# Four GpSimd operations of each message chunk written into VectorE's program

## The chip, the cores and the metric

The kernel runs on one core of a Trainium2 chip. The metric is the device time of one execution in microseconds; it was taken three times for the kernel before. Engine names are those of the profile: PE (TensorE), DVE (VectorE), ACT (ScalarE), POOL (GpSimd), SP (the queue that only issues transfers here).

## What is computed

A graph of 100,000 nodes with 64 features and 50,000 edges, sorted by destination, goes through two residual blocks. The first is layer norm, ReLU and three graph-convolution layers. The second is layer norm, ReLU and a hyperbolic graph attention over 8 relations and 4 heads. The part that matters here is the end of the second block:

```
msg_t = sum over r of (edge type == r) * h_t[src] @ rel_weight[r]   # (E, 4 heads, 64)
msg_h = exp_map_zero(msg_t)
w     = alpha * lam
num   = segment_sum(w[..., None] * msg_h, dst)
den   = segment_sum(w, dst) + EPS
mid   = project_to_ball(num / den[..., None])
agg_t = mean(log_map_zero(mid), axis=1)       # mean over the 4 heads
x     = x + exp_map_zero(agg_t)
```

## The kernel before

The 50,000 edges are laid on 128 partitions by 392 slots (`SC`), and each partition's slots are cut into 49 chunks (`NCH`) of `C` = 8. Several stages run one after the other: index preparation and gathers, dense layers over all nodes, three graph-convolution layers over the chunks, an attention stage that computes scores, and last the **message stage**, which the change is in. Each engine has its own program, written out by hand; order on an engine is the order of the code, and engines meet only at semaphores. The loops of the message stage go over pairs of chunks (`i`) and the two buffers of a pair (`s`), so chunk `t` is `2*i + s`.

In the message stage PE transposes source rows, makes relation masks (line 820) and multiplies the masked rows by the relation weights (line 841) into PSUM. ACT copies the products and their squares out (`raw_out`, lines 890 and 891), copies the masks (line 883), and evaluates square roots, tanh and logarithms. DVE's turn `t` (`message_dve`, `turn`) interleaves three parts of three different chunks:

- Part A, chunk `t`: sums of squares (L997), the factors, the scaling of 8 x 4 x 64 products by them (L1096, into `prod`), then the running sum over the chunk's 8 slots. That is 16 `scalar_tensor_tensor` instructions (L1123; 128 and 136 columns in turn), each of which takes the slot before. Their results are in `aggs[s]`, one of two buffers (`xd` and `small` in the trace's names). ACT squares them (L921), DVE sums the squares (L1143).
- Part B, chunk `t - 1`: the denominators and the logarithm factor `kb[6]` (L1100, L1102) and, at the end of the turn, the last addition of two heads' halves into `upd` (L1147).
- Part C, chunk `t - 2`: the final factor `kc[1]` (L1073), one for each slot.

Between these steps DVE also makes the masked operands of the next chunks, eight a turn (L968, `masked`).

POOL does four arithmetic operations for each chunk. `weigh` multiplies the 4 heads of the running sums by `kb[6]` (L494, 2048 columns) and adds heads 2 and 3 to heads 0 and 1 (L498, 1024 columns). It waits for `mid`, which DVE raises after the first slot of the running sum, since that slot still reads the other buffer's last slot unweighed. `update` multiplies `upd` by the final factor (L481, 512 columns) and adds the residual row `selfr` (L485, 512 columns) into `o1`. Then `scatter` copies the chunk's 8 columns of indices (L1257) and issues 8 indirect transfers of `o1` into `out` (L468). DVE's L1147 waits for `weighed`, POOL's for `factor`, the loads of `selfr`, and for the scatter that used the same `o1` buffer before.

SP loads sources and residual rows and stores the sums. Its order in a turn is `load_sources`, `load_x1` (which waits for the output `o` of chunk `t - 2`), `store_sums` (which waits for the running sums of chunk `t`).

The last turns stand outside the loop. Chunk 48 closes the running sum, its head sums are fetched by one indirect transfer (L519), added (L1135), and turns 49 and 50 finish parts B and C of what is left.

Of the kernel before, what the change touches and what calls it, by code (L numbers as in the profile page):

```python
# [1 line left out]

# [7 lines left out]
ALU = mybir.AluOpType  # L31
# [3 lines left out]
P = 128  # L35
N, E, D, R, H = 100000, 50000, 64, 8, 4
C = 8
# [3 lines left out]
NCH = SC // C  # L41
# [17 lines left out]
def build(nc, x, src, dst, etype, w, b, rel_weight, attn_vec, out):  # L59
    with ExitStack() as ctx:  # L60
# [177 lines left out]
        s_x1 = [sem(f"message_x1_loaded{s}") for s in range(2)]  # L238
        sm = {}
        for name in ("step", "ohc", "oh_ps", "oh", "mask_ps", "mask", "sources", "xm", "raw", "rawsb", "squares", "log",  # L240
                     "norms", "tanh_in", "tanh", "ln", "scaled", "agg", "aggsq", "upd", "updsq", "mid",
                     "factored", "weighed", "factor", "rescaled", "idx_head", "o", "chain_end", "carry"):
            sm[name] = sem("msg_" + name)


# [200 lines left out]
        def attention_pool(pool, gather_pass, stage):  # L446
            for s in range(2):
                pool.wait_ge(s_ust[s], dmas(2, NCH // 2 + 1 - s, s))

            def free(i, s):  # L450
                if isinstance(i, int) and i == 0:
                    return [(sems_layer["used"], 3 * NCH)]
                return [(sa["used"], 2 * i + s - 1), (sa["ps_t"], 2 * i + s - 1), (s_hst[s], 16 * i)]

            gather_pass(4, row_of_src, table[3], D, ROWS - 1, free, reverse=True, ring=rows64)
            for s in range(2):
                pool.wait_ge(s_rows[s], used(5, 0, s) * (16 * C))

            def scatter(i, s):
                k = 2 * i + s  # L460
                if not (isinstance(i, int) and i == 0):
                    pool.wait_ge(s_out[s], i * (16 * C))
                stage(idx_out, k, s)
                pool.wait_ge(sm["o"], k + 1)
                pool.wait_ge(s_idxr, 7 * NCH + k + 1)
                pool.sem_inc(s_turn, 1)  # L466
                for c in range(C):
                    pool.indirect_dma_start(out=out[:, :],  # L468
                                            out_offset=bass.IndirectOffsetOnAxis(ap=idxr[:, s, c:c + 1], axis=0),
                                            in_=o1[:, s, c, :], in_offset=None, bounds_check=N - 1,  # L470
                                            oob_is_err=False).then_inc(s_out[s], 16)

            def update(i, s):

                t = 2 * i + s
                pool.wait_ge(sm["factor"], t + 1)
                pool.wait_ge(s_x1[s], 16 * (i + 1))
                if not (isinstance(i, int) and i == 0):
                    pool.wait_ge(s_out[s], i * (16 * C))  # L479
                pool.sem_inc(s_turn, 1)  # L480
                nc.gpsimd.tensor_tensor(upd, upd, bc(kc[1].rearrange("p (c k) -> p c k", k=1), [P, C, D]), ALU.mult) \  # L481
                    .then_inc(sm["rescaled"], 1)
                pool.wait_ge(sm["rescaled"], t + 1)
                pool.sem_inc(s_turn, 1)  # L484
                nc.gpsimd.tensor_tensor(o1[:, s, :, :], upd, selfr[:, s, :, 0:D], ALU.add).then_inc(sm["o"], 1)  # L485

            def weigh(i, s):

                t = 2 * i + s
                pool.wait_ge(sm["mid"], t + 1)  # L490
                pool.wait_ge(s_sums[s], 16 * (i + 1))
                pool.sem_inc(s_turn, 1)
                by_head = aggs[s][:, :, 0:H * D].rearrange("p c (h o) -> p c h o", o=D)
                nc.gpsimd.tensor_tensor(by_head, by_head, bc(kb[6].rearrange("p (c h k) -> p c h k", h=H, k=1), [P, C, H, D]),  # L494
                                        ALU.mult).then_inc(sm["factored"], 1)
                pool.wait_ge(sm["factored"], t + 1)
                pool.sem_inc(s_turn, 1)
                nc.gpsimd.tensor_tensor(aggs[s][:, :, 0:2 * D], aggs[s][:, :, 0:2 * D], aggs[s][:, :, 2 * D:4 * D], ALU.add) \  # L498
                    .then_inc(sm["weighed"], 1)

            weigh(0, 0)
            update(0, 0)
            weigh(0, 1)
            scatter(0, 0)
            update(0, 1)
            weigh(1, 0)
            scatter(0, 1)
            with pool.Fori(1, NCH // 2 - 1) as i:
                for s in range(2):
                    update(i, s)  # L510
                    weigh(i + s, 1 - s)
                    scatter(i, s)
            update(NCH // 2 - 1, 0)
            weigh(NCH // 2 - 1, 1)

            for s in range(2):
                pool.wait_ge(s_sums[s], 16 * (NCH // 2 + 1 - s))
            pool.wait_ge(sm["idx_head"], 1)
            pool.indirect_dma_start(out=headsum[:], out_offset=None, in_=msums[:, :],  # L519
                                    in_offset=bass.IndirectOffsetOnAxis(ap=idx_head[:, 0:1], axis=0),  # L520
                                    bounds_check=SLOTS - 1, oob_is_err=False).then_inc(s_headsum, 16)
            scatter(NCH // 2 - 1, 0)
            update(NCH // 2 - 1, 1)
            weigh(NCH // 2, 0)
            scatter(NCH // 2 - 1, 1)
            update(NCH // 2, 0)
            scatter(NCH // 2, 0)
            for s in range(2):
                pool.wait_ge(s_out[s], (NCH // 2 + 1 - s) * 16 * C)  # L529
# [428 lines left out]
        def message_dve(dve):  # L958
# [31 lines left out]
            def turn(i, s, t, stages="ABC", ahead=2, first=False, last_chunk=False):  # L990
# [79 lines left out]
                    a2 = done(V.tensor_tensor(heads(ka[3]), heads(thA), factor(t), ALU.mult))  # L1070
                if Cc:
                    done.wait(c1)
                    V.tensor_tensor(kc[1], kc[0], thC, ALU.mult).then_inc(sm["factor"], 1)  # L1073
                if A:
                    done.wait(a1)
                    a1 = done(V.tensor_scalar(ka[0], ka[0], -1.0, 1.0, ALU.mult, ALU.add))
# [14 lines left out]
                if A:  # L1091
                    done.wait(a1)
                    a1 = done(V.tensor_tensor(ka[2], ka[1], ka[3], ALU.mult))
                    V.tensor_tensor(prod[:, :, H * D:H * D + H], heads(ka[1]), heads(tA), ALU.mult)
                    done.wait(a1)
                    V.tensor_tensor(by_head(prod), by_head(rawsb), over_features(ka[2]), ALU.mult).then_inc(sm["scaled"], 1)  # L1096
                if B:

                    dve.wait_ge(sm["ln"], t + 1)
                    b1 = done(V.tensor_tensor(kb[6], logs[:, CH:2 * CH], logs[:, 2 * CH:3 * CH], ALU.subtract))  # L1100
                    done.wait(b1)
                    ins = V.scalar_tensor_tensor(kb[6], kb[6], 0.5 / H, kb[4], ALU.mult, ALU.mult)  # L1102
                    if A:
                        done(ins)
                    else:
                        ins.then_inc(sm["mid"], 1)
                if A:
                    dve.wait_ge(sm["scaled"], t + 1)
                    if not (isinstance(i, int) and i == 0):
# [4 lines left out]
                    for c in range(n):  # L1114
                        for half in range(2):
                            q = parts[half]
                            if marks[half]:
                                done.wait(marks[half])
                            if c == 0 and first:
                                ins = V.tensor_copy(mine[:, 0, q], prod[:, 0, q])  # L1120
                            else:
                                before = other[:, C - 1, q] if c == 0 else mine[:, c - 1, q]
                                ins = V.scalar_tensor_tensor(mine[:, c, q], before, cont[:, bass.ds(t * C + c, 1)],  # L1123
                                                             prod[:, c, q], ALU.mult, ALU.add)
                            if c == 0 and half == 1 and B:

                                done.wait(done(ins))
                                dve.sem_inc(sm["mid"], 1)
                            elif c < n - 1 or half == 0:
                                marks[half] = done(ins)  # L1130
                    if last_chunk:
                        ins.then_inc(sm["chain_end"], 1)
# [2 lines left out]
                        V.tensor_tensor(mine[:, C - 1, :], headsum[:], bank[0][:, 0:MW], ALU.add).then_inc(sm["agg"], 1)  # L1135
                    else:
                        ins.then_inc(sm["agg"], 1)
                if ahead == 2:
                    for c in range(3):
                        masked(t + 2, c)  # L1140
                if A:
                    dve.wait_ge(sm["aggsq"], t + 1)
                    a1 = done(V.tensor_reduce(ka[4], sqa.rearrange("p c (h o) -> p (c h) o", o=D), AX.X, ALU.add))  # L1143
                if B:

                    dve.wait_ge(sm["weighed"], t)
                    V.tensor_tensor(upd, other[:, :, 0:D], other[:, :, D:2 * D], ALU.add).then_inc(sm["upd"], 1)  # L1147
                if A:
                    done.wait(a1)
# [803 lines left out]
```

## Time and profile before

| What | Value |
|---|---|
| runs of the kernel before | 5298.89, 5303.53, 5307.24 us (median 5303.53) |
| span of the profiled execution | 5302.1 us, 58405 instructions |
| DVE busy | 3502.1 us, 66% of the span |
| POOL busy | 3448.2 us, 65% |
| PE busy | 2992.7 us, 56% |
| ACT busy | 2315.6 us, 44% |
| message stage | about 3769 to 5302 us of the span |

The shares are means over stages that have different limits; only the message stage is changed. The profiled execution has no time beside its span; the span lies 1.4 us under the median of the runs. A busy time is from the start of an instruction to its end, so time in which an instruction has begun but is held up counts as busy.

### The profile page before, as it was taken

How to read it: one execution, taken by the hardware profiler on the slowest of the kernel's cores; microseconds unless marked ns; L12 is line 12 of the kernel's file. 1: busy time of each engine (PE TensorE's matmuls, PEld its weight loads, DVE VectorE, ACT ScalarE, POOL GpSimd, SP SyncE). 2: the span in 40 equal slices, each digit the busy share in tenths (PEclk: the TensorE clock that was granted, in tenths of full speed). 3: DMA queues.
4: the chain of work that ended last, by engine and by line, in shares of the span. 5: the costliest groups of instructions: out<-in, count | busy, mean ns of one | idle time of the engine just before them, and what ended most of it. 6: DMA issues, size and time to landing. Idle time of an engine off the chain costs nothing. (4 is left out here: it accounts for less than half of the span.)

```text
span 5302.1 us, 58405 instructions
## 1 busy us (share of the span) xinstructions
PE 2992.7 (56%) x11497; PEld 2117.0 (40%) x11497; DVE 3502.1 (66%) x6048; ACT 2315.6 (44%) x4634; POOL 3448.2 (65%) x3348
## 2 busy tenths in 40 slices
PE   3766772002555556665555544444677777777772
PEld 2333431002444434443444434443455545555451
DVE  6777783004777733333555556666799999999996
ACT  2545552002444434443545544444355545545452
POOL 6777677777777757776777757775055555555555
PEclk9889896555555555555555555555788888888886
DMA  4777752001222222222333322221222222222221
GB/s 149 245 239 248 258 185 82 1 1 37 64 65 63 65 55 69 70 66 58 109 110 110 105 78 66 66 70 49 44 65 71 68 65 76 65 74 66 64 72 39
DMA packets 501237, 470.60 MB, mean 89 GB/s; under 512 B 374672, under 2 KB 380398, under 8 KB 494130
## 3 DMA queue, kind: packets, MB, share of 16 engines
q1 hardware_dynamic: 378246, 263.72, 17.1%
q0 software_dynamic: 87856, 76.92, 6.8%
q10 hardware_dynamic: 35100, 129.62, 6.4%
q14 instruction: 28, 0.23, 0.0%
q8 instruction: 7, 0.11, 0.0%
HBM read 225.97 MB, written 274.11 MB: 94 GB/s over the span
## 5 line engine op out<-in xcount | busy, mean ns | idle before, releaser
L1271 POOL DMA_INDIRECT rows<-table,idxr x1176 | 1249.6, 1063 | 462.9 <-issue 340.5
L841 PE MATMUL bank<-relw,xm 128*128 128x256 f32 x3136 | 891.0, 440 | 241.5 <-DVE xm L968 241.4
L841 PEld LDWEIGHTS bank<-relw,xm 128*128 128x128 f32 x3136 | 665.0, 220 | 431.8 <-issue 295.4
L1862 PE MATMUL bank<-ident,zbuf 128*128 128x128 f32 x588 | 163.9, 434 | 1057.4 <-DVE zbuf L1425 1057.4
L1401 DVE TENSOR_TENSOR_SCAN prod<-prod 128x576 f32<-128x576 f32 x147 | 199.1, 1355 | 607.1 <-ACT prod L1783 606.1
L1899 PEld LDWEIGHTS bank<-agghead,ident 128*128 128x128 f32 x2352 | 531.8, 330 | 163.1 <-issue 149.0
L1271 POOL DMA_INDIRECT rows<-nodes,idxr x392 | 457.3, 1167 | 153.7 <-issue 111.6
L1271 POOL DMA_INDIRECT rows<-x_in,idxr x392 | 448.9, 1145 | 157.9 <-issue 113.2
L1862 PEld LDWEIGHTS bank<-ident,zbuf 128*128 128x128 f32 x588 | 105.1, 217 | 1114.2 <-DVE zbuf L1425 1114.2
L1899 PE MATMUL bank<-agghead,ident 128*128 128x64 f32 x2352 | 511.4, 411 | 12.9 <-ACT agghead L1792 12.9
L468 POOL DMA_INDIRECT out<-outs,idxr x392 | 399.3, 1019 | 153.5 <-issue 113.6
L1302 POOL DMA_INDIRECT nodes<-datar,idxr x392 | 396.9, 1013 | 154.3 <-issue 111.0
L1879 PE MATMUL bank<-hT,wblk 128*128 128x512 f32 x588 | 348.5, 700 | 173.5 <-ACT hT L1697 153.3
L1792 ACT ACTIVATE agghead<-prod,headend 128x64 f32<-128x64 f32 x1176 | 366.6, 394 | 167.9 <-DVE prod L1401 165.7
L1862 PE MATMUL bank<-ident,hT 128*128 128x128 f32 x1764 | 349.2, 334 | 58.5 <-ACT hT L1697 55.8
L1808 ACT ACTIVATE lnq<-lnc 128x1024 f32<-128x1024 f32 (+1 forms) x98 | 82.6, 843 | 653.7 <-DVE lnc L1361 597.3
L1862 PEld LDWEIGHTS bank<-ident,hT 128*128 128x128 f32 x1764 | 277.3, 184 | 210.7 <-issue 123.8
L1913 PE MATMUL bank<-hT,wblk 128*128 128x512 f32 x294 | 304.7, 1139 | 99.2 <-ACT hT L1799 99.2
L1356 DVE TENSOR_REDUCE lns<-rows 128x8 f32<-128x512 f32 x49 | 33.6, 686 | 489.3 <-DMA rows<-nodes,idxr 489.3
L968 DVE TENSOR_TENSOR xm<-bank,masks 128x512 f32<-128x512 f32 x392 | 255.3, 672 | 17.2 <-ACT masks L883 10.8
L1697 ACT ACTIVATE hT<-bank,bcol 128x512 f32<-128x512 f32 x294 | 201.9, 687 | 141.3 <-PE bank L1879 63.8
L481 POOL TENSOR_TENSOR lnc<-lnc,score 128x512 f32<-128x512 f32 x49 | 51.2, 1044 | 299.4 <-DVE score L1073 299.4
(305 smaller groups left out, 6652.4 us busy)
## 6 DMA issues: line engine op xcount, KB each, us to landing
table<-outs ACTq DMA_DIRECT2D x144, 512.0 KB
table<-outs SPq DMA_DIRECT2D x147, 256.0 KB, 2.2
selfr<-table SPq DMA_DIRECT2D x147, 256.0 KB, 3.1
nodes<-x_in SPq DMA_DIRECT2D x25, 1062.5 KB, 7.1
msums<-xd SPq DMA_DIRECT2D x25, 1056.0 KB
msums<-small SPq DMA_DIRECT2D x24, 1056.0 KB
dots<-hsrc SPq DMA_DIRECT2D x98, 256.0 KB
out<-outs ACTq DMA_DIRECT2D x48, 512.0 KB
```

The costliest lines, as they stand in the source:

```text
L468: pool.indirect_dma_start(out=out[:, :], out_offset=bass.IndirectOffsetOnAxis(ap=idxr[:, s, c:c + 1], axis=0), in_=o1[:, s, c, :], in_offs ...
L841: ins = nc.tensor.matmul(bank[4 + c // 2][:, 256 * (c % 2):256 * (c % 2) + 256], xm[:, c, q * P:(q + 1) * P], relw[:, q, :], start=(q == 0 ...
L968: nc.vector.tensor_tensor(xm[:, c, :].rearrange("p (q e) -> p q e", q=4), bc(bank[c // 4][:, c % 4 * P:(c % 4 + 1) * P].rearrange("p (k e) ...
L1271: pool.indirect_dma_start(out=ring[:, s, c, 0:width], out_offset=None, in_=table_[:, :], in_offset=bass.IndirectOffsetOnAxis(ap=idxr[:, s, ...
L1302: pool.indirect_dma_start(out=nodes.rearrange("n (a b) -> (n a) b", b=4), out_offset=bass.IndirectOffsetOnAxis(ap=idxr[:, s, c:c + 1], axi ...
L1401: V.tensor_tensor_scan(scan_sum, scan_cont, scan_g, 0.0, ALU.mult, ALU.add).then_inc(sl["chain"], 1)
L1697: nc.scalar.activation(hT[:, 2 * a + l % 2, :], bank[a][:], ACT.Relu, bias=bcol[:, l - 1:l]) \
L1792: ins = nc.scalar.activation(agghead[:, c, :], sums[:, :, 1 + c], ACT.Copy, scale=headend[:, bass.ds(t * C + c, 1)])
L1862: ins = nc.tensor.transpose(bank_[:, q * P:(q + 1) * P], source(q), ident[:])
L1879: nc.tensor.matmul(bank[a][:], wblk[:, l, :], now, start=True, stop=True).then_inc(sd["z"], 1)
L1899: ins = nc.tensor.matmul(bank[6][:, 0:D], ident[:], agghead[:, c, :], start=first_chunk and c == 0, stop=False)
L1913: nc.tensor.matmul(bank[1][:], wblk[:, L, :], hT[:, 0, :], start=True, stop=True).then_inc(sl["mm"], 1)
```

## The change

POOL's `weigh` and `update` are removed, and the four operations are issued by DVE with the same operands. The two of part C stand behind L1096, in front of the logarithm factor and the running sum. The multiplication of part B stands behind the running sum, the addition behind three `masked` instructions. DVE takes over their waits: for the residual rows (`s_x1`), for the scatter of the `o1` buffer's last use (`s_out`), and for the store of the sums that are to be multiplied in place (`s_sums`). The semaphores `mid`, `factored`, `weighed`, `factor` and `rescaled` go, and with `mid` the wait of DVE for its own first slot. POOL keeps the index copy and the scatter, which waits for `o` as before.

```diff
-            def update(i, s):
-                t = 2 * i + s
-                pool.wait_ge(sm["factor"], t + 1)
-                pool.wait_ge(s_x1[s], 16 * (i + 1))
...
-                nc.gpsimd.tensor_tensor(upd, upd, bc(kc[1].rearrange("p (c k) -> p c k", k=1), [P, C, D]), ALU.mult) \
-                    .then_inc(sm["rescaled"], 1)
...
-                nc.gpsimd.tensor_tensor(o1[:, s, :, :], upd, selfr[:, s, :, 0:D], ALU.add).then_inc(sm["o"], 1)
-            def weigh(i, s):
...
             with pool.Fori(1, NCH // 2 - 1) as i:
                 for s in range(2):
-                    update(i, s)
-                    weigh(i + s, 1 - s)
                     scatter(i, s)
...
                     V.tensor_tensor(by_head(prod), by_head(rawsb), over_features(ka[2]), ALU.mult).then_inc(sm["scaled"], 1)
+                if Cc:
+                    done.wait(c1)
+                    c1 = done(V.tensor_tensor(upd, upd, bc(kc[1].rearrange("p (c k) -> p c k", k=1), [P, C, D]), ALU.mult))
+                    dve.wait_ge(s_x1[s], 16 * i)
+                    if not (isinstance(t, int) and t < 4):
+                        dve.wait_ge(s_out[s], (i - 1) * (16 * C))
+                    done.wait(c1)
+                    V.tensor_tensor(o1[:, s, :, :], upd, selfr[:, s, :, 0:D], ALU.add).then_inc(sm["o"], 1)
...
-                            if c == 0 and half == 1 and B:
-                                done.wait(done(ins))
-                                dve.sem_inc(sm["mid"], 1)
-                            elif c < n - 1 or half == 0:
+                            if c < n - 1 or half == 0:
                                 marks[half] = done(ins)
...
+                if B:
+                    done.wait(b1)
+                    before_i, before_s = (i, 0) if s == 1 else (i - 1, 1)
+                    dve.wait_ge(s_sums[before_s], 16 * (before_i + 1))
+                    w1 = done(V.tensor_tensor(by_head(other), by_head(other), over_features(kb[6]), ALU.mult))
                 if ahead == 2:
                     for c in range(3):
                         masked(t + 2, c)
+                if B:
+                    done.wait(w1)
+                    w1 = done(V.tensor_tensor(other[:, :, 0:2 * D], other[:, :, 0:2 * D], other[:, :, 2 * D:4 * D], ALU.add))
...
                 if B:
-                    dve.wait_ge(sm["weighed"], t)
+                    done.wait(w1)
                     V.tensor_tensor(upd, other[:, :, 0:D], other[:, :, D:2 * D], ALU.add).then_inc(sm["upd"], 1)
```

## Rows read from the trace of the kernel before

**Rows 1.** Busy time by engine in one stretch of the message stage: length, then engines.

```profile
core 0: us, PE busy (x) PEld busy (x) DVE busy (x) ACT busy (x) POOL busy (x), PEclk, DMA share, GB/s
4600.00:5200.00 600.00, 441.15 (x1757) 311.08 (x1756) 576.06 (x1241) 304.77 (x538) 335.24 (x260) 0.85 0.25 67
```

**Rows 2.** Timeline of DVE: line 1000 in turn 2 and in turn 48.

```profile
3842.10 0.68 DVE L1000 TENSOR_REDUCE score<-lnc 128x8 f32<-128x512 f32 x1
...
5222.80 0.68 DVE L1000 TENSOR_REDUCE score<-lnc 128x8 f32<-128x512 f32 x1
```

**Rows 3.** Timeline of POOL in one turn: start, duration, line, operands, idle before.

```profile
4600.10 1.04 POOL L481 TENSOR_TENSOR lnc<-lnc,score 128x512 f32<-128x512 f32 x1 [5.90 <-DVE score L1073]
4601.32 1.27 POOL L485 TENSOR_TENSOR outs<-lnc,selfr 128x512 f32<-128x512 f32 x1 [0.18 <-POOL lnc L481]
4606.45 3.62 POOL L494 TENSOR_TENSOR xd<-xd,score 128x2048 f32<-128x2048 f32 x1 [3.86 <-DVEq L1128]
4610.24 2.44 POOL L498 TENSOR_TENSOR xd<-xd 128x1024 f32<-128x1024 f32 x1 [0.18 <-POOL xd L494]
4612.63 0.25 POOL L1257 COPY idxr<-idx_out 128x8 int32 x1
4613.76 1.05 POOL L468 DMA_INDIRECT out<-outs,idxr  x1 [0.88 <-POOL idxr L1257]
```

**Rows 4.** Timeline of DVE in the same turn.

```profile
4600.10 1.08 DVE L1082 TENSOR_TENSOR score<-score 128x32 f32<-128x32 f32 x1
...
4602.89 2.29 DVE L1096 TENSOR_TENSOR prod<-hT,score 128x2048 f32<-128x2048 f32 x1
4605.10 0.18 DVE L1100 TENSOR_TENSOR score<-score 128x32 f32<-128x32 f32 x1
...
4605.50 0.62 DVE L1123 SCALAR_TENSOR_TENSOR small<-xd,cont,prod 128x128 f32<-128x128 f32 x2
4606.45 9.31 DVE L1123 SCALAR_TENSOR_TENSOR small<-small,cont,prod 128x128 f32<-128x128 f32 x14 [0.33 <-DVE small L1123]
4615.69 1.87 DVE L968 TENSOR_TENSOR xm<-bank,masks 128x512 f32<-128x512 f32 x3
4617.74 2.29 DVE L1143 TENSOR_REDUCE score<-lnq 128x32 f32<-128x2048 f32 x1 [0.18 <-ACT lnq L921]
4619.94 0.68 DVE L1147 TENSOR_TENSOR lnc<-xd 128x512 f32<-128x512 f32 x1
```

**Rows 5.** Timeline of DVE in the next turn: lines 1082 and 1100.

```profile
4630.27 0.19 DVE L1082 TENSOR_TENSOR score<-score 128x32 f32<-128x32 f32 x1
...
4635.11 0.18 DVE L1100 TENSOR_TENSOR score<-score 128x32 f32<-128x32 f32 x1
```

**Rows 6.** Timeline of DVE in turns 0 and 1, before POOL's first arithmetic.

```profile
3804.52 3.82 DVE L1123 SCALAR_TENSOR_TENSOR xd<-xd,cont,prod 128x128 f32<-128x128 f32 x14
3808.26 1.88 DVE L968 TENSOR_TENSOR xm<-bank,masks 128x512 f32<-128x512 f32 x3
...
3821.15 0.18 DVE L1082 TENSOR_TENSOR score<-score 128x32 f32<-128x32 f32 x1
...
3824.55 0.18 DVE L1100 TENSOR_TENSOR score<-score 128x32 f32<-128x32 f32 x1
```

**Rows 7.** Line 1123's busy time and count in two stretches of 1.93 us.

```profile
4613.76:4615.69 1.93, 1.93 (x8) 0.50 0.04 12
...
3806.33:3808.26 1.93, 1.93 (x8) 1.00 0.00 0
```

**Rows 8.** PE's waits from 4000 to 5200 us: total us, times, longest.

```profile
PE bank L841 <- DVE xm L968: 210.9, 45, 6.1
PE bank L820 <- ACT masks L883: 81.6, 40, 2.1
```

**Rows 9.** Timeline at the end: first transfers of chunks 46 and 48, and DVE's L1147.

```profile
5250.30 1.02 POOL L468 DMA_INDIRECT out<-outs,idxr  x1 [0.88 <-issue]
...
5271.32 0.69 DVE L1147 TENSOR_TENSOR lnc<-xd 128x512 f32<-128x512 f32 x1 [6.38 <-POOL xd L498]
...
5285.79 1.02 POOL L468 DMA_INDIRECT out<-outs,idxr  x1 [0.86 <-POOL idxr L1257]
```

More of the change, by code:

```diff
@@ L240, in build @@
         for name in ("step", "ohc", "oh_ps", "oh", "mask_ps", "mask", "sources", "xm", "raw", "rawsb", "squares", "log",
-                     "norms", "tanh_in", "tanh", "ln", "scaled", "agg", "aggsq", "upd", "updsq", "mid",
-                     "factored", "weighed", "factor", "rescaled", "idx_head", "o", "chain_end", "carry"):
+                     "norms", "tanh_in", "tanh", "ln", "scaled", "agg", "aggsq", "upd", "updsq", "idx_head", "o", "chain_end", "carry"):
             sm[name] = sem("msg_" + name)
@@ L471, in scatter @@
                                             oob_is_err=False).then_inc(s_out[s], 16)
-            def update(i, s):
-                t = 2 * i + s
-                pool.wait_ge(sm["factor"], t + 1)
-                pool.wait_ge(s_x1[s], 16 * (i + 1))
-                if not (isinstance(i, int) and i == 0):
-                    pool.wait_ge(s_out[s], i * (16 * C))
-                pool.sem_inc(s_turn, 1)
-                nc.gpsimd.tensor_tensor(upd, upd, bc(kc[1].rearrange("p (c k) -> p c k", k=1), [P, C, D]), ALU.mult) \
-                    .then_inc(sm["rescaled"], 1)
-                pool.wait_ge(sm["rescaled"], t + 1)
-                pool.sem_inc(s_turn, 1)
-                nc.gpsimd.tensor_tensor(o1[:, s, :, :], upd, selfr[:, s, :, 0:D], ALU.add).then_inc(sm["o"], 1)
-            def weigh(i, s):
[L489 to L503, printed above, removed]
             scatter(0, 0)
-            update(0, 1)
-            weigh(1, 0)
             scatter(0, 1)
@@ L509, in attention_pool @@
                 for s in range(2):
-                    update(i, s)
-                    weigh(i + s, 1 - s)
                     scatter(i, s)
-            update(NCH // 2 - 1, 0)
-            weigh(NCH // 2 - 1, 1)
             for s in range(2):
@@ L522, in attention_pool @@
             scatter(NCH // 2 - 1, 0)
-            update(NCH // 2 - 1, 1)
-            weigh(NCH // 2, 0)
             scatter(NCH // 2 - 1, 1)
-            update(NCH // 2, 0)
             scatter(NCH // 2, 0)
@@ L1072, in turn @@
                     done.wait(c1)
-                    V.tensor_tensor(kc[1], kc[0], thC, ALU.mult).then_inc(sm["factor"], 1)
+                    c1 = done(V.tensor_tensor(kc[1], kc[0], thC, ALU.mult))
                 if A:
@@ L1101, in turn @@
                     done.wait(b1)
[L1102 to L1106, printed above, removed]
+                    b1 = done(V.scalar_tensor_tensor(kb[6], kb[6], 0.5 / H, kb[4], ALU.mult, ALU.mult))
                 if A:
```

## The prediction

> **What bounds the kernel now.** I read the message stage by stretches first, then one turn engine by engine. By stretches, DVE is busy 576 us of 600, PE 441, ACT 305 and POOL 335 [rows 1]. DVE is the engine without slack, so a turn lasts as long as DVE's list of instructions. Line 1000 starts at 3842.10 us in turn 2 and at 5222.80 us in turn 48, so a turn lasts 1380.70 / 46 = 30.02 us [rows 2].
>
> A busy engine is not always a working one. So the second view is POOL's and DVE's timelines laid side by side. POOL's four operations take 1.04, 1.27, 3.62 and 2.44 us [rows 3], 8.37 us together. At 4600.10 us, where L481 starts, DVE's L1082 lasts 1.08 us; in the next turn, where it ran before L481, it lasts 0.19 [rows 4, 5]. At 4606.45 us, where L494 starts, DVE's running sum comes almost to a halt: lines 1123 begin at 4605.50 and the next line at 4615.69, 10.19 us for 16 instructions [rows 4]. In turn 0, when POOL had no arithmetic yet, 14 such instructions took 3808.26 - 3804.52 = 3.74 us, or 0.267 each [rows 6]. At that pace 16 take 4.27 us. The reader is to see that DVE's 96% contains several microseconds a turn in which it stands behind POOL.
>
> **What the change removes.** Per turn, all from start to start:
>
> - In the running sum 10.19 - 4.27 = 5.92 us, which includes the 0.33 us wait that raises `mid` [rows 4, 6]. Without that wait it is 5.59, most of POOL's L494 and L498 together, 6.06 us [rows 3].
> - In the stretch from L1082 to L1100, 5.00 us in one turn and 4.84 in the next, against 3.40 in turn 1, which has no part C on POOL [rows 4 to 6]. The mean loss is 1.52 us, of L481's and L485's 2.31 [rows 3].
> - L1143 waits 0.18 us for ACT's squares [rows 4]. Behind the change a 2048-column multiplication stands between, so this wait goes.
>
> Together 7.62 us.
>
> The Trainium skill has the mechanism, in SBUF — State Buffer, section Who interferes with whom: a DVE instruction with two SBUF inputs contends with a GpSimd instruction that reads SBUF, and the loser is blocked for a whole instruction. By that rule, with all of POOL's 8.37 us lost to DVE, the kernel would gain 46 x (8.37 - 5.59 - 1.52) = 58 us more than I forecast. The trace agrees with the mechanism, since one L1123 and L494 share 4606.45 us as their start, but shows 7.11 us lost of the 8.37; I keep to the rows.
>
> **What it adds to DVE.** The 2048-column multiplication has the operands of L1096 in kind: heads by a factor spread over features. That takes 2.29 us, or 2.21 from its start to that of L1100 [rows 4]. A 512-column addition takes 0.68 us (L1147) [rows 4], and the two of part C are taken at that, 1.36 together; the second depends on the first, so I allow no overlap. The 1024-column addition isn't in the trace on DVE: 0.68 and 2.29 bound it, and on the line through them it takes 1.22. Sum 2.21 + 1.22 + 1.36 = 4.79; with the 0.07 us that neighbours overlap (2.29 against 2.21) counted on each, 4.55. I take 4.7. If the four took POOL's durations, 8.37, the turn would grow by 0.75 us; L1096 and L1147, the same shapes on DVE, speak against that.
>
> The added waits I cost at nothing. `s_x1` and `s_out` concern a load and a scatter issued two turns earlier, `s_sums` the store of the turn before: about 27 us at the least, while from a chunk's first transfer at 4613.76 [rows 3] eight take about 11 us. If one were not covered, the running sum and everything behind it on DVE would queue, and ACT's squares with it. `load_x1` is now issued after DVE's addition, some 4 us later against L1096, but it is used two turns later, and SP's next entry, `store_sums`, waits for the running sum anyway, so SP delays nothing.
>
> **What else could set the turn.** The net is 7.62 - 4.7 = 2.9 us, and the turn 27.1. PE waits 210.9 us for DVE's masked operands and 81.6 for ACT's masks in 40 turns, 7.3 us a turn [rows 8]; the gain takes less than half of that. The loop that could close is products, ACT's copy, next turn's L997. ACT squares the running sums before it copies the last products. The sums now end about 4 us sooner against L1096, which frees ACT too.
>
> **The scatter moves.** POOL now issues its eight transfers right behind the addition, beside the running sum. Before, the first of them ran beside its last steps. From 4613.76 to 4615.69, with a descriptor instruction running [rows 3], 8 records of line 1123 fall into 1.93 us; in the same length of turn 0, with POOL idle, also 8 [rows 7]. So I cost it at nothing. The same page and section of the Trainium skill says that a GpSimd instruction that only writes SBUF does not hold such a DVE instruction. The index copy (0.25 us) [rows 3] stays and reads SBUF; at worst it holds DVE 0.25 us a turn, 11 us in all.
>
> **Ends.** Turn 1 gains its running sum, about 5.9, and pays 3.4 (multiplication and 1024-column addition): 2.5 us. At the end, turn 48 gains about 1.5 and 5.4 (14 steps) and pays 1.4: 5.5 us until the head sums are asked for. Behind that, chunk 46's scatter starts at 5250.30 and chunk 48's at 5285.79, though two scatters of eight need only some 21 us: POOL's 8.37 us of arithmetic stand between them, then another 2.3 for chunk 48, and DVE waits 6.38 us for POOL [rows 3, 9]. DVE does that work while POOL issues, but pays about 3.4 more behind the head sums. Of the 14 us between scatters I take 9.5, bounds 4 and 12. So the end gives 15 us, 10 to 18.
>
> **Sum.** 46 turns x 2.9 = 133, plus 2.5 and 15, is 151 us off 5302.1: 5151 us of span. The span lies 1.4 us below the median; 5152 us, about 2.9% less. Unknown costs: additions 4.55 to 4.87 a turn, the index copy 0 to 0.25, semaphore handling up to 0.3 (the size of the 0.33 wait of rows 4). That makes 2.2 to 3.1 a turn, and with the ends 5302 - 114 = 5188 down to 5302 - 164 = 5138. A little more may come if DVE's stalls outside the two stretches also go: 5125. The likeliest case's range is 5125 to 5190.
>
> **Rivals.**
>
> 1. **Another engine binds part of the way.** PE or ACT answers late, and half of the 2.9 us comes back as waits of L997 or L968: 5302 - 46 x 1.45 - 17.5, about 5219. For it: PE waits in a fixed order with ACT, and 2.0 us a turn of its waits are for ACT [rows 8]. Against it: 5.3 us a turn are for DVE. Chance 0.10.
> 2. **The scatter holds the running sum (slower).** If a descriptor instruction holds DVE as POOL's arithmetic does, six of the eight meet the running sum, the multiplication and the addition: 6 x 1.05 = 6.3 us lost, 3.4 net a turn, and 5303 + 46 x 3.4 - 17, about 5442. It decides above 2.9 / 6 = 0.48 us held by each. For it: most of the scatter did not run beside the running sum before. Against it: the 8 of rows 7. Chance 0.04.
> 3. **Nothing is freed, and 4.7 us are added to a full engine (slower).** The turn would be 34.7: 5303 + 46 x 4.7, about 5520. For it: DVE's 576 of 600 [rows 1]. Against it: the halts that start with POOL's instructions. This is the advice of the Trainium skill, Perfetto Trace Analysis, section Optimizing Scalar/DVE Operations, that a saturated DVE may gain by giving work away, GpSimd included; the same section adds that with the port these two share it might not help. The rows bear out the second half. Chance 0.02.
>
> **Chances.** The forecast 0.83; rival 1 0.10; rival 2 0.04; rival 3 0.02; within 0.2% 0.01, if late answers eat all of it. A measurement of this kernel can tell about 0.2%. Faster 0.93, same 0.01, slower 0.06. The range 5125 to 5205 holds the likeliest case and part of rival 1.
>
> **What would show it.** Right: POOL without arithmetic in the stage; the 16 instructions of line 1123's kind in about 4.3 us; the stretch from L1082 to the end of L1096 shorter by 1.5; the multiplication near 2.29 and the 1024-column addition near 1.2; L1143 without a wait; a turn of 27 us; chunk 48's scatter starting about 20 us after chunk 46's or a little more. Wrong: steps of the running sum that stretch when the scatter begins, waits of L997 for ACT's copies, waits of L1123 or of the addition into `o1` for a transfer, or a 2048-column multiplication far over 2.3 us.

## The result and the profile after

The changed kernel takes 5124.4 us (median of 4 runs, 5114.04 to 5133.18); the kernel before took 5301.2 us beside it. The ratio is 0.9663, with a 95% interval from 0.9648 to 0.9677: 3.4% faster. The forecast was 5152 us with a range of 5125 to 5205, so the gain was forecast too small: the time lies 27.6 us below the forecast and 0.6 us below the range, less than the 19 us by which the four runs differ. The profiled run (5114.04 us, span 5112.2) is the fastest of the four.

POOL's and DVE's timelines of one turn of the changed kernel, as in [rows 3] and [rows 4]. Columns are start, duration, engine, line, operands and the idle time before. Line 1066 is the running sum now (L1123 before), L1034 was L1096, L1047 was L1100, L1091 was L1143, L1095 was L1147, L906 was L968.

```profile
4600.27 0.68 DVE L1038 TENSOR_TENSOR lnc<-lnc,score 128x512 f32<-128x512 f32 x1
4600.99 0.69 DVE L1043 TENSOR_TENSOR outs<-lnc,selfr 128x512 f32<-128x512 f32 x1
4601.60 0.18 DVE L1047 TENSOR_TENSOR score<-score 128x32 f32<-128x32 f32 x1
...
4602.10 0.62 DVE L1066 SCALAR_TENSOR_TENSOR small<-xd,cont,prod 128x128 f32<-128x128 f32 x2
...
4602.64 3.81 DVE L1066 SCALAR_TENSOR_TENSOR small<-small,cont,prod 128x128 f32<-128x128 f32 x14
4602.65 0.99 POOL L446 DMA_INDIRECT out<-outs,idxr  x1 [12.65 <-DVE outs L1043]
...
4606.37 2.28 DVE L1082 TENSOR_TENSOR xd<-xd,score 128x2048 f32<-128x2048 f32 x1
...
4606.54 2.97 POOL L446 DMA_INDIRECT out<-outs,idxr  x1 [0.30 <-issue]
...
4608.57 1.88 DVE L906 TENSOR_TENSOR xm<-bank,masks 128x512 f32<-128x512 f32 x3
...
4610.37 1.21 DVE L1088 TENSOR_TENSOR xd<-xd 128x1024 f32<-128x1024 f32 x1
...
4611.50 2.27 DVE L1091 TENSOR_REDUCE score<-lnq 128x32 f32<-128x2048 f32 x1
...
4624.03 0.19 DVE L1020 TENSOR_TENSOR score<-score 128x32 f32<-128x32 f32 x1
...
4627.42 0.68 DVE L1038 TENSOR_TENSOR lnc<-lnc,score 128x512 f32<-128x512 f32 x1
```

The 16 instructions of the running sum take 4606.37 - 4602.10 = 4.27 us, where they took 10.19. From the start of L1020 (L1082 before) to the start of what follows the scaling L1034 it is 4627.42 - 4624.03 = 3.39 us, where it was 5.00 and 4.84. The added operations take 2.28, 1.21, 0.68 and 0.69 us; from the start of each to the start of the next instruction it is 2.20, 1.13, 0.72 and 0.61, together 4.66. L1091 waits for nothing. One row was not foreseen: POOL's fourth descriptor instruction (DMA_INDIRECT, which issues one indirect transfer) takes 2.97 us; it begins beside DVE's 2048-column multiplication.

Line 938 (L1000 before) in turns 2 and 48, the first transfers of chunks 46 and 48, and line 906's instructions (count, shortest, median and longest in ns, first and last start):

```profile
3810.22 0.68 DVE L938 TENSOR_REDUCE score<-lnc 128x8 f32<-128x512 f32 x1
5045.03 0.68 DVE L938 TENSOR_REDUCE score<-lnc 128x8 f32<-128x512 f32 x1
5066.83 1.02 POOL L446 DMA_INDIRECT out<-outs,idxr  x1 [0.88 <-issue]
5095.95 0.98 POOL L446 DMA_INDIRECT out<-outs,idxr  x1 [0.86 <-issue]
L906 DVE TENSOR_TENSOR xm<-bank,masks x392: 622/680/692, 3740.8 to 5025.8; 128x512 f32<-128x512 f32 x196
```

A turn lasts (5045.03 - 3810.22) / 46 = 26.84 us, against 30.02 [rows 2]. The last row is the surprise. The first masked operand marks the start of the message stage. It starts at 3740.8 us. The same row of the kernel before, which the prediction did not use:

```profile
L968 DVE TENSOR_TENSOR xm<-bank,masks x392: 624/677/692, 3768.7 to 5199.0; 128x512 f32<-128x512 f32 x196
```

Before, it started at 3768.7 us. So the message stage became 1533.4 - 1371.4 = 162.0 us shorter, and 28 us were gained ahead of it, where not a line was changed.

### The profile page after: what moved, and what is told of

Same layout as the page of the kernel before. It is cut to its first block and busy times, and to the rows that moved or that the text cites. A ratio compares the mean times of both kernels' runs of the same rounds, so it can differ in the third digit from the quotient of the medians.

```text
span 5112.2 us, 58399 instructions
## 1 busy us (share of the span) xinstructions
PE 2937.5 (57%) x11497; PEld 2083.7 (41%) x11497; DVE 3384.5 (66%) x6244; ACT 2317.9 (45%) x4634; POOL 3126.3 (61%) x3152
## 5 line engine op out<-in xcount | busy, mean ns | idle before, releaser
L1219 POOL DMA_INDIRECT rows<-table,idxr x1176 | 1234.1, 1049 | 463.4 <-issue 341.0
L446 POOL DMA_INDIRECT out<-outs,idxr x392 | 515.7, 1316 | 908.3 <-DVE outs L1043 796.8
L779 PE MATMUL bank<-relw,xm 128*128 128x256 f32 x3136 | 849.5, 425 | 178.5 <-DVE xm L906 176.6
L779 PEld LDWEIGHTS bank<-relw,xm 128*128 128x128 f32 x3136 | 639.3, 211 | 357.5 <-issue 221.6
L1219 POOL DMA_INDIRECT rows<-nodes,idxr x392 | 454.5, 1159 | 154.1 <-issue 111.7
L1219 POOL DMA_INDIRECT rows<-x_in,idxr x392 | 436.1, 1113 | 157.0 <-issue 112.3
L906 DVE TENSOR_TENSOR xm<-bank,masks 128x512 f32<-128x512 f32 x392 | 255.3, 673 | 15.8 <-ACT masks L821 9.4
L821 ACT CAST masks<-bank 128x512 bf16<-128x512 f32 x392 | 216.5, 597 | 15.8 <-PE bank L758 15.8
```

The lines of the kernel that those rows point to most:

```text
L446: pool.indirect_dma_start(out=out[:, :], out_offset=bass.IndirectOffsetOnAxis(ap=idxr[:, s, c:c + 1], axis=0), in_=o1[:, s, c, :], in_offs ...
L779: ins = nc.tensor.matmul(bank[4 + c // 2][:, 256 * (c % 2):256 * (c % 2) + 256], xm[:, c, q * P:(q + 1) * P], relw[:, q, :], start=(q == 0 ...
L821: nc.scalar.copy(masks[:, q, 512 * half:512 * half + 512], bank[2 + n % 2][:]).then_inc(sm["mask"], 1)
L906: nc.vector.tensor_tensor(xm[:, c, :].rearrange("p (q e) -> p q e", q=4), bc(bank[c // 4][:, c % 4 * P:(c % 4 + 1) * P].rearrange("p (k e) ...
L1219: pool.indirect_dma_start(out=ring[:, s, c, 0:width], out_offset=None, in_=table_[:, :], in_offset=bass.IndirectOffsetOnAxis(ap=idxr[:, s, ...
```

## The experiments

**Both kernels again.** No edit. They are to say whether the 28 us ahead of the message stage are the spread of runs.

> The kernel before, unchanged. The prediction was for a change of the message stage alone, yet in the trace of the changed kernel the stages ahead of it end 28 us earlier too (first masked operand at 3740.8 us, 3768.7 before). Theory S (spread): the stages ahead vary by that much from run to run whatever the kernel, so here too the first masked operand may start anywhere from 3740 to 3770 us and the median descriptor instruction of the gathers may take 0.998 to 1.006 us. Theory L (the program): the stages ahead are faster because POOL's program is another one; then here the gathers' median is 1.006 us again, the message stage starts at 3765 to 3772 us, and the runs lie at 5298 to 5307 us.

> The changed kernel, unchanged. Theory S: the start of the message stage lies anywhere from 3740 to 3770 us, with total times of 5114 to 5140 us. Theory L: it starts at 3738 to 3752 us again, the gathers' median descriptor instruction takes 0.998 us, and the ratio to the kernel before is 0.966 again. Both expect a message stage of 1371 us, 162 us less than before.

The kernel before: 5300.97 us, ratio 0.9999 (0.9989 to 1.0008). The changed kernel: 5117.69 us beside 5300.49, ratio 0.9658 (0.9642 to 0.9674). The masked operands and one pass of gathers, first of the kernel before again, then of the changed kernel again:

```profile
L968 DVE TENSOR_TENSOR xm<-bank,masks x392: 627/682/692, 3768.5 to 5197.1; 128x512 f32<-128x512 f32 x196
L1271 POOL DMA_INDIRECT rows<-x_in,idxr x392: 1000/1005/7550, 33.7 to 645.8; - x196
```

```profile
L906 DVE TENSOR_TENSOR xm<-bank,masks x392: 627/684/696, 3736.3 to 5021.9; 128x512 f32<-128x512 f32 x196
L1219 POOL DMA_INDIRECT rows<-x_in,idxr x392: 992/997/8200, 33.5 to 637.6; - x196
```

Theory L holds: the kernel before starts its message stage at 3768.5 again (3768.7 above), the changed one at 3736.3, and a gather's descriptor instruction takes 1.005 us in the one and 0.997 in the other. Two of the three groups of gathers, in the kernel before and in the changed one, first pair (busy us, then mean ns):

```profile
L1271 POOL DMA_INDIRECT rows<-table,idxr x1176 | 1249.6, 1063 | 462.9 <-issue 340.5
L1271 POOL DMA_INDIRECT rows<-x_in,idxr x392 | 448.9, 1145 | 157.9 <-issue 113.2
```

```profile
L1219 POOL DMA_INDIRECT rows<-table,idxr x1176 | 1234.1, 1049 | 463.4 <-issue 341.0
L1219 POOL DMA_INDIRECT rows<-x_in,idxr x392 | 436.1, 1113 | 157.0 <-issue 112.3
```

With the third group (457.3 us before, 454.5 after) the changed kernel's gathers are 31.1 us less busy, and 35.5 us less in the second pair, while the message stage starts 27.9 and 32.2 us earlier. So the time gained ahead lies in these instructions. The message stages are 5300.2 - 3768.5 = 1531.7 and 5108.3 - 3736.3 = 1372.0 us, the same as in the first pair within 2 us.

**One half at a time.** First the two operations of part C alone on DVE. `weigh`, `mid` and `weighed` stay as they were.

```diff
+                if Cc:
+                    done.wait(c1)
+                    c1 = done(V.tensor_tensor(upd, upd, bc(kc[1]...), ALU.mult))
...
+                    V.tensor_tensor(o1[:, s, :, :], upd, selfr[:, s, :, 0:D], ALU.add).then_inc(sm["o"], 1)
...
-                    update(i, s)
                     weigh(i + s, 1 - s)
                     scatter(i, s)
```

> Only the two operations of part C go to DVE; the two weighing operations stay on POOL. Theory P (DVE stands still while POOL reads): the stretch from L1082 to the end of L1096 loses its 1.5 us a turn and DVE pays 1.33, the running sum stays at 10 us: about 0.2 us a turn, so the message stage is 0 to 20 us shorter. Theory W (DVE is simply full and pays for what it is given): 1.33 us a turn more, about 60 us longer. For the stages ahead: theory L expects them to move with POOL's program, theory S nothing.

5272.2 us, ratio 0.9942 (0.9925 to 0.9959). The message stage is 5281.3 - 3759.8 = 1521.5 us, 12 us shorter than before: theory P's 0 to 20. The running sum still stands behind POOL; L1076 is here the scaling that was L1096, L1112 the running sum, both DVE's:

```profile
4616.82 2.29 DVE L1076 TENSOR_TENSOR prod<-hT,score 128x2048 f32<-128x2048 f32 x1
...
4621.71 9.32 DVE L1112 SCALAR_TENSOR_TENSOR xd<-xd,cont,prod 128x128 f32<-128x128 f32 x14 [0.33 <-DVE xd L1112]
```

Then the two weighing operations alone on DVE. `update` stays on POOL, and L1147 waits for `o` in the place of `weighed`, so that it does not overwrite `upd` early.

```diff
-                    weigh(i + s, 1 - s)
...
+                    w1 = done(V.tensor_tensor(by_head(other), by_head(other), over_features(kb[6]), ALU.mult))
...
+                    w1 = done(V.tensor_tensor(other[:, :, 0:2 * D], other[:, :, 0:2 * D], other[:, :, 2 * D:4 * D], ALU.add))
...
-                    dve.wait_ge(sm["weighed"], t)
+                    done.wait(w1)
+                    if Cc:
+                        dve.wait_ge(sm["o"], t - 1)
```

> Only the two weighing operations go to DVE; the two of part C stay on POOL. Theory P: the running sum goes from 10.2 to 4.3 us, DVE pays 3.35 us, the stretch from L1082 to the end of L1096 keeps its 1.5 us of standing still: 2.7 us a turn, the message stage 125 to 150 us shorter. Theory W: 3.35 us a turn more, about 155 us longer.

5151.0 us, ratio 0.972 (0.9703 to 0.9736); the message stage is 5147.1 - 3762.7 = 1384.4 us, 149 us shorter. The running sum is short, and the scaling is still held (L1076 again, L1099 is the running sum):

```profile
4600.19 3.35 DVE L1076 TENSOR_TENSOR prod<-hT,score 128x2048 f32<-128x2048 f32 x1
...
4604.42 3.85 DVE L1099 SCALAR_TENSOR_TENSOR xd<-xd,cont,prod 128x128 f32<-128x128 f32 x14
```

Theory W is out for both halves. The halves add up: 12 + 149 = 161 of 162 us. Nearly all of the gain comes from the weighing.

**POOL's work without its results.** The changed kernel with arithmetic on POOL that nobody waits for, once reading SBUF, once only writing it. The output is not touched.

```diff
                 pool.wait_ge(sm["o"], k + 1)
...
+                for n, w in enumerate((1024, 1024, 512)):
+                    pool.wait_ge(s_scr, 3 * k + 1 + n)
...
+                    nc.gpsimd.tensor_tensor(scr[:, 0:w], scr[:, 0:w], scr2[:, 0:w], ALU.mult).then_inc(s_scr, 1)
```

```diff
                 pool.wait_ge(sm["o"], k + 1)
...
+                for n in range(6):
+                    pool.wait_ge(s_scr, 6 * k + 1 + n)
...
+                    nc.gpsimd.memset(scr, 1.0).then_inc(s_scr, 1)
```

> The changed kernel, with three multiplications on POOL (1024, 1024 and 512 columns, operands and result in SBUF that nothing uses) issued in front of each chunk's scatter, so that they run beside DVE's running sum. No other engine waits for them or for anything behind them but the scatter. Theory P (DVE stands still while POOL reads SBUF, whatever for): the running sum goes from 4.3 back to about 10 us, the turn from 27.1 to about 32.8 us, the whole to about 5380 us. Theory W (DVE stood still because it waited for POOL's results): nothing changes, 5110 to 5135 us.

> The changed kernel, with six memsets of 1024 columns on POOL in the same place, which write SBUF and read nothing; again nobody waits for them. Theory P1 (only POOL's reads hold DVE): the running sum stays at 4.3 us and the turn at 27.1, 5110 to 5135 us in all. Theory P2 (any POOL instruction on SBUF holds DVE): the running sum grows by the time of the memsets, and the turn by several microseconds, over 5250 us in all.

5392.2 us with the multiplications, 5146.4 with the memsets (one run each). The timelines, first with the multiplications (L1076 is the running sum, L1092 the multiplication behind it), then with the memsets:

```profile
4617.01 2.72 DVE L1076 SCALAR_TENSOR_TENSOR xd<-small,cont,prod 128x128 f32<-128x128 f32 x2
4619.65 6.90 DVE L1076 SCALAR_TENSOR_TENSOR xd<-xd,cont,prod 128x128 f32<-128x128 f32 x14
4626.48 2.27 DVE L1092 TENSOR_TENSOR small<-small,score 128x2048 f32<-128x2048 f32 x1
...
4616.97 2.35 POOL L452 TENSOR_TENSOR rows<-rows,h 128x1024 f32<-128x1024 f32 x1 [12.36 <-DVE outs L1053]
4619.59 2.35 POOL L452 TENSOR_TENSOR rows<-rows,h 128x1024 f32<-128x1024 f32 x1 [0.27 <-POOL rows L452]
4622.11 1.36 POOL L452 TENSOR_TENSOR rows<-rows,h 128x512 f32<-128x512 f32 x1 [0.18 <-POOL rows L452]
```

```profile
4620.95 0.62 DVE L1076 SCALAR_TENSOR_TENSOR small<-xd,cont,prod 128x128 f32<-128x128 f32 x2
4621.49 3.82 DVE L1076 SCALAR_TENSOR_TENSOR small<-small,cont,prod 128x128 f32<-128x128 f32 x14
4625.22 2.28 DVE L1092 TENSOR_TENSOR xd<-xd,score 128x2048 f32<-128x2048 f32 x1
...
4621.88 0.95 POOL L452 MEMSET rows<- 128x1024 f32 x1 [0.15 <-POOL rows L452]
```

With 6.06 us of POOL's multiplications beside it the running sum takes 4626.48 - 4617.01 = 9.47 us; beside the memsets it takes 4625.22 - 4620.95 = 4.27. DVE waited for no result of POOL's in either. So the halt needs no waiting for POOL's results: POOL's multiplications hold DVE's instructions with two inputs in SBUF, and POOL's memsets, which only write, do not. That it is the reading in the multiplications follows as far as a memset differs from them in nothing else that matters. The rule of the Trainium skill that the prediction cites from SBUF — State Buffer, section Who interferes with whom, agrees with both results.

The total with the memsets is 11 us above the expected range, though the turn is 26.90 us against 26.84. The message stage, 5144.6 - 3757.2 = 1387.4 us, is 16 us longer than the changed kernel's, 12.6 of them from turn 48 on, where POOL's memsets stand ahead of each of the last scatters; and it starts 16 us later.

**POOL's work in another place.** If only instructions with two SBUF inputs suffer, POOL can work for nothing beside the others. After the 2048-column multiplication come three masked operands, which read one input from PSUM and one from SBUF, and a reduction, which reads one tensor. First the 1024-column addition is given back to POOL there, between the fourth and fifth transfer. `weigh` is here the addition alone, and waits for the multiplication on DVE:

```diff
+                transfers(i, s, 0, 4)
+                if not last:
+                    weigh(i + s, 1 - s)
+                transfers(i, s, 4, 4)
```

> The changed kernel with the 1024-column addition given back to POOL, but started only when DVE's 2048-column multiplication is done and between the fourth and fifth transfer of the scatter, so that it runs beside three masked operands (one input in PSUM) and the reduction of line 1091 (one input). Theory P: these DVE instructions don't stand still, so DVE saves 1.13 us a turn, 52 us in all: about 5066 us. Theory O (any of POOL's arithmetic costs DVE its own duration): the turn grows by 2.4 - 1.1 = 1.3 us, about 5180 us.

Then part C's operations too, its product in `o1`, and the whole scatter behind them. At the end SP stores the last sums ahead of the last residual rows.

```diff
+                if not last:
+                    weigh(i + s, 1 - s)
+                pool.wait_ge(sm["factor"], k + 1)
...
+                nc.gpsimd.tensor_tensor(o1[:, s, :, :], upd, bc(kc[1]...), ALU.mult).then_inc(sm["rescaled"], 1)
+                if not last:
+                    pool.wait_ge(sm["upd"], k + 2)
...
+                nc.gpsimd.tensor_tensor(o1[:, s, :, :], o1[:, s, :, :], selfr[:, s, :, 0:D], ALU.add).then_inc(sm["o"], 1)
...
+                transfers(i, s, 0, C)
```

> As the one with the addition, but the two operations of part C go back to POOL too: the multiplication behind the addition, beside the same DVE instructions, the addition of the residual row behind line 1095, beside the reduction of line 935. DVE keeps the 2048-column multiplication alone. Theory P: 2.46 us a turn less than the changed kernel, 113 us, so about 5005 us, as long as POOL's 2.44 + 1.04 us fit into the 4.2 us that the masked operands and line 1091 take. Theory O: slower than the changed kernel by some 2 us a turn, 5210 us.

5108.0 us, ratio to the kernel before 0.9631 (0.9614 to 0.9647), and 5056.6 us, ratio 0.9534 (0.9518 to 0.955). The second is the fastest kernel of this study, 1.3% below the changed one. Its timeline (L1105 the multiplication, L938 the masked operands, L1111 and L967 the reductions, L1117 the last addition of part B):

```profile
4603.48 2.29 DVE L1105 TENSOR_TENSOR small<-small,score 128x2048 f32<-128x2048 f32 x1
4605.69 1.88 DVE L938 TENSOR_TENSOR xm<-bank,masks 128x512 f32<-128x512 f32 x3
4607.48 2.28 DVE L1111 TENSOR_REDUCE score<-lnq 128x32 f32<-128x2048 f32 x1
4609.68 0.68 DVE L1117 TENSOR_TENSOR lnc<-small 128x512 f32<-128x512 f32 x1
4610.57 2.29 DVE L967 TENSOR_REDUCE score<-outs 128x32 f32<-128x2048 f32 x1
...
4605.96 2.35 POOL L451 TENSOR_TENSOR small<-small 128x1024 f32<-128x1024 f32 x1 [6.03 <-DVE small L1105]
4608.27 1.03 POOL L475 TENSOR_TENSOR outs<-lnc,score 128x512 f32<-128x512 f32 x1
4610.64 1.27 POOL L482 TENSOR_TENSOR outs<-outs,selfr 128x512 f32<-128x512 f32 x1 [1.33 <-DVE lnc L1117]
```

Beside POOL's 2.35, 1.03 and 1.27 us the DVE instructions keep their durations (1.88, 2.28 and 2.29 us). Theory P is right in kind and too large in size: the message stages are 5112.0 - 3772.2 = 1339.8 and 5062.2 - 3775.7 = 1286.5 us, 32 and 85 below the changed kernel's 1371.4, where 52 and 113 were expected. Part of that is at the end: from turn 48 on the two kernels take 72.6 and 78.9 us, the changed one 67.2, since POOL's chain behind the head sums is longer again. The rest is in the turns, 26.03 and 24.75 us against 26.84. In the second kernel the scatter now runs beside DVE's small operations on factors, and some of these last longer:

```profile
4613.48 0.41 DVE L976 TENSOR_SCALAR score<-score 128x8 f32<-128x8 f32 x1
```

Its median is 0.17 us. From 3900 to 4950 us 132 of the small operations last at least 0.1 us longer than the shortest on their line; every one of them starts 0.54 to 0.71 us behind the start of a descriptor instruction (the one here began at 4612.89), and the changed kernel has no such operation in that time. Averaged over 40 turns, the stretches that hold them grow by 0.39 us. So the scatter is not free beside every DVE instruction. Both kernels also start the message stage late, at 3772 and 3776 us, which cost them some 30 us.

**What makes the gathers slower.** In the traces so far the median descriptor instruction of the gathers' first pass took either 0.997 us or 1.004 to 1.007. Four more kernels, one run each: the changed kernel with one small `tensor_tensor` on POOL ahead of the message stage (it has 4 columns, not the 32 that the expectations name), the changed kernel and the kernel before with 31 memsets of two columns there, and the update alone on DVE with the one `tensor_tensor`.

```diff
+            nc.gpsimd.tensor_tensor(datar[:, 0, 0, :], datar[:, 0, 1, :], datar[:, 0, 2, :], ALU.mult)
             scatter(0, 0)
```

> The changed kernel with one tensor_tensor of 32 columns on POOL ahead of the message stage, on data that nothing uses. So far the gathers' median descriptor instruction was 1.004 to 1.007 us in five programs and 0.997 in four. Theory T (the slower gathers come with any tensor_tensor in POOL's program): 1.005 us, the message stage starts at 3760 us or later. Theory Z (they come with the size and layout of POOL's program): 0.997 us with so small an addition, start at 3735 to 3760 us. The update alone on DVE speaks against T already, since it kept two tensor_tensor and had 0.997.

> The changed kernel with 31 memsets of two columns on POOL ahead of the message stage, which bring POOL's program to the length it had before the change, with no tensor_tensor. Theory T: 0.997 us for a descriptor instruction of the gathers, start of the message stage at 3735 to 3760 us. Theory Z: may go to 1.005 us, start at 3760 us or later. A third result, 0.997 us and a late start, would say that the two are not one thing.

> The kernel before with the same 31 memsets. Theory T: 1.005 us, start of the message stage at 3760 to 3775 us as ever. Theory Z: may go to 0.997 us, start earlier by 10 to 30 us, and the total by as much.

> The kernel with the update alone on DVE was the exception: two tensor_tensor on POOL, and still 0.997 us for a median descriptor instruction of the gathers. Here one tensor_tensor of 32 columns on unused data is added to it, ahead of the message stage, as in the changed kernel with one tensor_tensor. If the form of that instruction makes the gathers slow: 1.005 us and a start of the message stage at 3760 to 3775 us. If it is where things come to lie in POOL's program, and a tensor_tensor is only one thing that shifts it: 0.997 us can stay, with a start at 3735 to 3760 us.

5137.1, 5122.9, 5296.8 and 5271.2 us. One pass of the gathers and the masked operands, in the first, second and fourth of them:

```profile
L1220 POOL DMA_INDIRECT rows<-x_in,idxr x392: 1000/1005/7572, 33.5 to 646.5; - x196
L907 DVE TENSOR_TENSOR xm<-bank,masks x392: 627/683/693, 3761.9 to 5048.9; 128x512 f32<-128x512 f32 x196
```

```profile
L1222 POOL DMA_INDIRECT rows<-x_in,idxr x392: 992/997/8193, 33.4 to 637.9; - x196
L909 DVE TENSOR_TENSOR xm<-bank,masks x392: 627/684/695, 3747.7 to 5034.7; 128x512 f32<-128x512 f32 x196
```

```profile
L1261 POOL DMA_INDIRECT rows<-x_in,idxr x392: 991/997/8216, 33.6 to 642.3; - x196
L949 DVE TENSOR_TENSOR xm<-bank,masks x392: 624/677/692, 3748.0 to 5169.4; 128x512 f32<-128x512 f32 x196
```

With one `tensor_tensor` of 4 columns, which runs at 3674.8 us, after every gather, the gathers of the changed kernel are slower in all passes, and the message stage starts 21 to 26 us later; that stage is 5135.3 - 3761.9 = 1373.4 us as ever. With 31 memsets the median stays, 0.997 us in the changed kernel (start 7 to 11 us later) and 1.004 in the kernel before (start at 3763.6). But the kernel with the update on DVE has two instructions of this form for each chunk, and with the added one three, and stays at 0.997. So theory T falls as a rule. Theory Z's size falls with the memsets; the layout of POOL's program is left as a guess that no run here tests.

The median is also not the whole. Two of the kernels with 0.997 us start the message stage at 3759.8 us (update on DVE) and 3757.2 (memsets beside). What the start does follow is the busy time of all three groups of gathers: over the 14 traces that sum lies between 2121 and 2161 us, and the start is 1611 to 1621 us more than it in every one.

## Why the prediction was right or wrong

- **The halts of DVE** were read rightly: 10.19 to 4.27 us in the running sum and 4.92 to 3.39 from L1082 on, as forecast within 0.01 us. That they came from POOL's arithmetic and not from waiting for its results was shown by the multiplications nobody waits for. There 6.06 us of POOL's cost the running sum 9.47 - 4.27 = 5.20, less than their whole time; the prediction kept to less than the whole, too (7.11 of 8.37).
- **The price on DVE** was right: 4.66 us against 4.7.
- **The turn** came out at 26.84 us against 27.1. The gain of 3.17 us in the place of 2.9 makes 12 us over 46 turns. 7.62 - 4.66 gives 2.96, so 0.2 us a turn was missing in the sum. Averaged over 40 turns of either trace, 0.13 of it lies between L1000 and L1082 (6.96 us before, 6.83 after), a stretch that the sum took as unchanged, and 0.07 in front of L1143: from the three masked operands before it to its start took 2.05 us, and the operands alone take 1.80 now, so the wait listed with 0.18 us cost 0.25.
- **The ends.** From the first masked operand to turn 2 the gain was (3842.10 - 3768.7) - (3810.22 - 3740.8) = 4.0 us, forecast 2.5. From turn 48 on it was 79.3 - 67.2 = 12.1, forecast 15: between the scatters of chunks 46 and 48 lie 29.1 us where 35.5 were [rows 9], 6.4 gained and not 9.5. The two errors nearly cancel: 16.1 us against 17.5.
- **The scatter costs DVE nothing**, as forecast; the running sum beside it takes 4.27 us, and rival 2 is out. That holds for this place in the turn: beside the small operations the scatter did cost something, in the kernel with three operations beside. What the prediction did not see is the other direction: POOL's descriptor instruction is held beside DVE's multiplication. In the loop POOL has time for that.
- **The sum is the step that failed.** The message stage gained 4.0 + 145.8 + 12.1 = 162 us where 151 were forecast; that alone would have given about 5140 us, inside the range. The sum took the span before and subtracted the message stage's gain alone, so it put the stages ahead at no change, without giving a reason. They ran 28 and 32 us shorter in the two profiled pairs, and the medians leave 177 - 162 = 15 us to them. Their gathers issue 1960 descriptor instructions, and 8 ns less on each is 16 us; with the longer ones among them the gathers are 31 and 36 us less busy in the two pairs. The range had no term for this. So of the 27.6 us by which the forecast was too high some 11 are the message stage, mostly the turn, some 15 the stages ahead, and the rest the median of the kernel before, 5301.2 us with the fourth run and 5303.5 without it.
- **Two slips of the working** change nothing: neighbours overlap by 2.29 - 2.21 = 0.08 us, not 0.07, which is what gives the 4.55; and 46 x 3.1 with 20.5 for the ends is 163 us, not 164.

Of rival 1 nothing came: from 3900 to 5000 us no wait of DVE on ACT or PE is listed, and the only one of any size is half a microsecond for its own line 1098 every second turn. Rival 3 is out by the result and by both halves.

What stays open: why the median gather takes 0.997 or 1.005 us by the program that follows it, and why the busy time of the gathers differs by up to 24 us among traces with the same 0.997.

## What to carry to other kernels

A busy engine may be standing still. Lay the timelines of DVE and POOL side by side: where a small instruction with two SBUF inputs lasts as long as POOL's arithmetic, that arithmetic costs DVE most of its own duration (5.20 of 6.06 us here), and doing it on DVE may be cheaper. Better still, here by 1.3%, was to keep three of the four operations on POOL beside DVE instructions with one SBUF input. And when a kernel is timed against another, compare the unchanged stages first; here they moved by up to 32 us.

## What the runs showed of the hardware

The hold goes both ways. In the changed kernel the longest of the scatter's descriptor instructions takes 5.36 us, and the mean is 1.316 us; before, the longest was 1.257. Four take over 5 us, all in turns outside the loop. This one begins inside the running sum, and the multiplication follows at once:

```profile
5005.46 0.61 DVE L1066 SCALAR_TENSOR_TENSOR xd<-small,cont,prod 128x128 f32<-128x128 f32 x2
5005.99 3.81 DVE L1066 SCALAR_TENSOR_TENSOR xd<-xd,cont,prod 128x128 f32<-128x128 f32 x14
5009.72 2.28 DVE L1082 TENSOR_TENSOR small<-small,score 128x2048 f32<-128x2048 f32 x1
...
5007.50 5.36 POOL L446 DMA_INDIRECT out<-outs,idxr  x1 [0.30 <-issue]
```

It ends at 5012.86, 0.86 us after the multiplication (5012.00). That is no accident of one turn: of the 392 descriptor instructions of the scatter 141 take 1.15 us or more, and every one of them ends 0.84 to 0.90 us after the end of a DVE instruction with two SBUF inputs (in 140 of them L1082, L1088 or L1095). The steps of the running sum let most of them through: three take 0.99 to 1.00 us beside them at 4602.65 to 4606.24 us, while the 5.36 us one is held from inside them on. What decides that was not found.

And a single small POOL instruction late in the program can go with another duration of the gathers before it: a median of 1.005 us with it and 0.997 without, in otherwise equal programs (one trace with it, two without). In another kernel the same instruction changed nothing (0.997 us).
